# Another order of GpSimd, ScalarE and VectorE around the first six pairs and the gate, with the prefix taken into y by multiply-add

**Profiler page.** One profiled execution on the slowest core, in us unless ns is written; L12 is line 12 of the kernel. 1 busy time (PEld: TensorE's weight loads), 2 busy tenths in 40 slices (PEclk: granted clock), 3 DMA queues, 4 the chain that ended last, 5 costly groups with the idle time before them and its releaser, 6 DMA issues.

```text
span 842.1 us, 11838 instructions; the slowest of 8 cores (836.4 to 842.1 us)
## 1 busy us (share of the span) xinstructions
PE 744.4 (88%) x4168; PEld 628.9 (75%) x4168; DVE 568.6 (68%) x822; ACT 557.1 (66%) x871; POOL 613.1 (73%) x430
## 2 busy tenths in 40 slices
PE   7988746757999999899999989899999998999797
PEld 6767636636788877787887878787888777888685
DVE  4775443423887758787877758578877686877853
ACT  5766543425879585858786857677786777788541
POOL 3359693158698899696997888786988996966600
PEclk9999878867999999999999989899999999999999
DMA  8322111110521233234343432224212413221940
GB/s 234 96 82 73 50 26 62 63 37 16 161 88 51 76 99 91 75 100 126 72 97 70 101 93 63 96 79 134 88 51 76 126 51 104 72 76 55 295 176 12
DMA packets 36570, 75.66 MB, mean 90 GB/s; under 512 B 4512, under 2 KB 5024, under 8 KB 36512
## 3 DMA queue, kind: packets, MB, share of 16 engines
q1 hardware_dynamic: 36512, 74.92, 30.5%
HBM read 74.57 MB, written 0.33 MB: 89 GB/s over the span
## 4 chain that ended last, share of the span: by engine, by line
PE 30%; DVE 28%; ACT 18%; issue 14%; POOL 6%; DMA 2%; SPq 0%; DVEq 0%; ACTq 0%; POOLq 0%
DVE conv L1177 19%; PE proj L1534 12%; PE misc L1488 5%; PE proj L1488 4%; ACT conv L878 4%; ACT decay L928 2%; DVE hs_f L1249 2%; ACT hs_hi L913 2%; PE turn L1647 2%; PE misc L1697 2%; ACT conv L884 2%; PE turn L1645 1%; PE misc L1698 1%; PE misc L1699 1%; DMA g_raw<-in_w 1%
## 5 line engine op out<-in xcount | busy, mean ns | idle before, releaser
L1177 DVE SCALAR_TENSOR_TENSOR conv<-proj,par,conv 128x1023 f32<-128x1023 f32 (+2 forms) x216 | 274.5, 1281 | 90.4 <-ACT conv L878 85.2
L687 POOL TENSOR_TENSOR hs_lo<-hs_f,hs_hi 128x896 fp32r<-128x896 f32 x63 | 135.3, 2150 | 46.7 <-ACT hs_hi L913 46.7
L878 ACT ACTIVATE conv<-proj,par 128x1024 f32<-128x1024 f32 x72 | 86.6, 1203 | 64.3 <-PE proj L1534 34.0
L1249 DVE TENSOR_TENSOR hs_f<-turn,weight 128x512 f32<-128x512 f32 (+1 forms) x128 | 73.7, 617 | 61.3 <-PE turn L1647 60.8
L1534 PE MATMUL proj<-h_hi,w_hi 128*128 128x512 f32 x240 | 99.5, 415 | 12.1 <-DVE conv L1177 6.1
L913 ACT ACTIVATE hs_hi<-hs_f 128x896 fp32r<-128x896 f32 x64 | 60.7, 948 | 65.8 <-DVE hid_dt L1255 65.8
L884 ACT ACTIVATE conv<-conv 128x1024 f32<-128x1024 f32 x72 | 76.1, 1057 | 31.7 <-DVE conv L1177 31.1
L1534 PE MATMUL proj<-h_lo,w_hi 128*128 128x512 f32 x240 | 96.6, 403 | 0.0
L1534 PE MATMUL proj<-t_hi,w_hi 128*128 128x512 f32 x180 | 77.2, 429 | 15.9 <-POOL t_lo L656 9.2
L697 POOL TENSOR_TENSOR g_lo<-g_raw,g_hi 128x512 fp32r<-128x512 f32 x64 | 86.2, 1379 | 0.0
L647 POOL TENSOR_TENSOR w_lo<-w_raw,w_hi 128x768 fp32r<-128x768 f32 x30 | 55.3, 1843 | 33.9 <-ACT w_hi L800 33.8
(11 more groups left out here) (228 smaller groups left out, 1903.5 us busy)
## 6 DMA issues: line engine op xcount, KB each, us to landing
w_raw<-in_w SPq DMA_DIRECT2D x72, 256.0 KB, 3.1
g_raw<-in_w SPq DMA_DIRECT2D x64, 256.0 KB, 3.8
wo_raw<-out_w SPq DMA_DIRECT2D x56, 256.0 KB, 4.1
f_raw<-w_ffn SPq DMA_DIRECT2D x11, 768.0 KB, 15.0
decay<-cs_rows SPq DMA_DIRECT2D x16, 512.0 KB, 4.2
xs<-x SPq DMA_DIRECT2D x4, 512.0 KB, 6.6
w_c<-in_w SPq DMA_DIRECT2D x8, 256.0 KB, 2.7
s_raw<-out_w SPq DMA_DIRECT2D x4, 256.0 KB, 3.3
```

The source lines that it names most:

```text
L687: nc.gpsimd.tensor_tensor(hs_lo[:, p % 2, :, part], hs_f[:, p % 2, :, part], hs_hi[:, p % 2, :, part].bitcast(F32), ALU.subtract).then_inc ...
L878: nc.scalar.activation(conv[:, k % CONV_SLOTS, :], proj[bank_of(k)][:, :], ACT.Identity, scale=tap_col(g, ct, TAPS - 1), bias=bias_col(g, ...
L1177: nc.vector.scalar_tensor_tensor(dst[:, back:], src[:, 0:TOKENS - back], tap_col(g, ct, TAPS - 1 - back), dst[:, back:], ALU.mult, ALU.add)\
L1249: nc.vector.tensor_tensor(per_head(hs_f[:, p % 2, c0:c1, m % 2 * P:m % 2 * P + P], True), src, wt, ALU.mult)
```

**Old kernel.**

- median of 3 runs: 842.86 us (842.8 to 846.64)
- profiled execution: 843.81 us, span of its slowest core 842.1 us
- busy over the span: TensorE 744.4, GpSimd 613.1, VectorE 568.6, ScalarE 557.1 us
- 50 to 130 us: TensorE busy 59.50 of 80 us, granted clock 0.85; GpSimd 65.54
- 130 to 250 us: TensorE busy 92.05 of 120 us, granted clock 0.86; GpSimd 69.78
- 330 to 450 us: TensorE busy 113.35 of 120 us, granted clock 0.99; VectorE 93.80
- 450 to 570 us: TensorE busy 111.89 of 120 us, granted clock 0.94; VectorE 86.23
- 570 to 690 us: TensorE busy 113.23 of 120 us, granted clock 0.99; VectorE 94.26

**Task.**

```python
Y_diag = jnp.einsum('bcijh,bcjhp->bcihp', M, hc)
...
Y_off = jnp.einsum('bclhn,bchpn,bhcl->bclhp', Ch, prev_states, jnp.exp(A_cs))
y = (Y_diag + Y_off).reshape(b, S, H_M, P_M)[:, :s] + D_res
y = y.reshape(b, s, D_INNER)
yg = y * jax.nn.silu(gate)
gsz = D_INNER // G_M
ygr = yg.reshape(b, s, G_M, gsz)
ygr = ygr * jax.lax.rsqrt(jnp.mean(ygr * ygr, axis=-1, keepdims=True) + EPS)
y = ygr.reshape(b, s, D_INNER) * gnorm_w
out = jnp.einsum('bsd,od->bso', y, out_proj_w)
```

**Modification.** A prefix was scaled into a buffer of its own (`y_off`) by one VectorE instruction and added to y by GpSimd. Now VectorE multiplies and adds each head's 64 columns straight into y, in four instructions for a pair of tiles, and GpSimd only multiplies by the gate. The mean square of a group is made on ScalarE, by a scaled Square with its sum and two small additions, and no longer on VectorE. In the first six pairs GpSimd, ScalarE and VectorE run their steps in another order: gating ahead of the second weight split, output splits a phase later, the token parts a pair earlier, the combination for the seventh pair last, mixing ahead of the taps. In all pairs the output splits of phase 5 come last on ScalarE. In the later pairs ScalarE takes the gate silu at the end of the pair that makes the gate, and the squares of y behind the hidden splits; mixing comes ahead of the additions of the output. Declarations that only follow from this are cut from the diff.

```diff
@@ -139,7 +139,8 @@
 
 
 GATE_SPLITS = {1: 0, 3: 1, 5: 2, 7: 3}
-OUT_SPLITS = {2: -1, 3: 0, 5: 1, 8: 2}
+OUT_SPLITS = {2: -1, 4: 0, 8: 2}
+OUT_SPLITS_LATE = {5: 1}
 SPANS = {2: 0, 4: 1, 6: 2, 8: 3}
 DECAYS = {3: 0, 5: 1, 7: 2, 0: -1}
 GATED = {0: -2, 2: -1, 4: 0, 6: 1}
@@ -154,6 +155,8 @@
 
 MISC_JOBS = [job for j in range(DUOS) for slot in "ABCD" for job in jobs(j, slot)]
 MISC_JOBS += [job for job in LAST_JOBS if job[0] in ("prefix", "yt")]
+Y_JOBS = [job for j in range(DUOS) for slot in "CD" for job in jobs(j, slot) if job[0] in ("prefix", "diag")]
+Y_JOBS += [("prefix", PAIRS - 2), ("diag", H2), ("prefix", PAIRS - 1)]
 
 
 def build(nc, x, valid, norm_w, in_w, params, dt_bias, a_log, d_heads, out_w, w_ffn, s_ffn, s_down, out):
...
@@ -700,8 +702,6 @@
                 pool.wait_ge(diag_ready, h + 1)
                 pool.wait_ge(off_ready, 2 * h + 2)
                 yh = y[:, h % 2, :]
-                nc.gpsimd.tensor_tensor(yh, yh, y_off[:, :], ALU.add).then_inc(ysum_ready, 1)
-                pool.wait_ge(ysum_ready, h + 1)
                 pool.wait_ge(gate_ready, h + 1)
                 nc.gpsimd.tensor_tensor(yh, yh, gate[:, h % 2, :], ALU.mult).then_inc(yg_ready, 1)
@@ -725,42 +725,60 @@
                     nc.gpsimd.tensor_tensor(to_end[:, c, :], a_tok[:, c + 1, :],
                                             to_end[:, c + 1, :] if n else a_tok[:, c + 2, :], ALU.add).then_inc(suffix_ready, 1)
 
-            for j in range(DUOS):
-                for k in (2 * j, 2 * j + 1):
-                    if 3 <= k + 2 < 2 * FAST:
-                        split_lo(k + 2)
-                    if k == 1:
-                        suffix_sums()
-                tile_hidden_lo(2 * j - 3)
-                for h in half_of(j, GATED):
-                    gated(h)
-                if j == FAST:
-                    token_lo(3)
-                if FAST <= j + 1 < DUOS:
-                    combine(j + 1)
-                tile_hidden_lo(2 * j - 2)
-                if FAST <= j + 1 < DUOS:
-                    quarters_lo(j + 1)
+            def gate_splits(j):
                 for h in half_of(j, GATE_SPLITS):
                     for t in range(4 * h, 4 * h + 4):
                         gate_lo(t)
-                for h in half_of(j, OUT_SPLITS):
+
+            def out_splits(j):
+                for h in half_of(j, OUT_SPLITS) + half_of(j, OUT_SPLITS_LATE):
                     if h < H1:
                         for t in range(4 * h, 4 * h + 4):
                             split_out_lo(t)
-                for h in half_of(j, ROOTS):
-                    root(h // 2)
+
+            for j in range(FAST):
+                if 3 <= 2 * j + 2 < 2 * FAST:
+                    split_lo(2 * j + 2)
+                for h in half_of(j, GATED):
+                    gated(h)
+                if j == 0:
+                    split_lo(3)
+                    suffix_sums()
+                tile_hidden_lo(2 * j - 2)
+                if 3 < 2 * j + 3 < 2 * FAST:
+                    split_lo(2 * j + 3)
+                gate_splits(j)
+                tile_hidden_lo(2 * j - 1)
                 if j == 1:
                     first_token_sums()
                 elif j == 2:
                     more_token_sums()
                 elif j == 3:
                     fourth_token_sum()
-                elif j == 4:
-                    token_lo(0)
-                    token_lo(1)
-                elif j == 5:
-                    token_lo(2)
+                out_splits(j)
+                if j == 4:
+                    for n in range(3):
+                        token_lo(n)
+                if j == FAST - 1:
+                    combine(FAST)
+                    quarters_lo(FAST)
+
+            for j in range(FAST, DUOS):
+                if j > FAST:
+                    tile_hidden_lo(2 * j - 3)
+                for h in half_of(j, GATED):
+                    gated(h)
+                if j == FAST:
+                    token_lo(3)
+                if j + 1 < DUOS:
+                    combine(j + 1)
+                tile_hidden_lo(2 * j - 2)
+                if j + 1 < DUOS:
+                    quarters_lo(j + 1)
+                gate_splits(j)
+                out_splits(j)
+                for h in half_of(j, ROOTS):
+                    root(h // 2)
 
             tile_hidden_lo(N_TILES - 3)
             for t in range(4 * H1, 4 * H2):
@@ -972,7 +990,15 @@
                     act.wait_ge(sq_ready, h)
                 if h >= 4:
                     act.wait_ge(ms_ready, h // 2 - 1)
-                nc.scalar.activation(sq[:, :], y[:, h % 2, :], ACT.Square, accum_out=half_sq[:, h % 4:h % 4 + 1]).then_inc(sq_ready, 1)
+                mean, other = half_sq[:, h % 4:h % 4 + 1], half_sq[:, (h - 1) % 4:(h - 1) % 4 + 1]
+                nc.scalar.activation(sq[:, :], y[:, h % 2, :], ACT.Square, scale=GROUP_CH ** -0.5, accum_out=mean).then_inc(sq_ready, 1)
+                act.wait_ge(sq_ready, h + 1)
+                if h % 2 == 0:
+                    nc.scalar.activation(mean, mean, ACT.Identity, bias=eps_col).then_inc(sum_sq_ready, 1)
+                else:
+                    act.wait_ge(sum_sq_ready, h // 2 + 1)
+                    act.wait_ge(rstd_ready, h // 2)
+                    nc.scalar.activation(ms_col, mean, ACT.Identity, bias=other).then_inc(ms_ready, 1)
 
             def split_out_hi(t):
                 raw, loaded, count = out_raw(t)
@@ -1005,9 +1031,13 @@
                         gate_silu(n)
                     elif kind == "yt":
                         high_part(n)
-                        square_sum(n)
                     elif kind == "c":
                         c_first_tap(n)
+
+            def squares_of_y(j):
+                for kind, n in jobs(j, "B"):
+                    if kind == "yt":
+                        square_sum(n)
 
             def c_silus(j, slot):
                 for kind, n in jobs(j, slot):
@@ -1019,45 +1049,51 @@
                     for t in range(4 * h, 4 * h + 4):
                         gate_hi(t)
 
-            def out_splits(j):
-                for h in half_of(j, OUT_SPLITS):
+            def out_splits(j, phases):
+                for h in half_of(j, phases):
                     if h < H1:
                         for t in range(4 * h, 4 * h + 4):
                             split_out_hi(t)
 
+            act.wait_ge(consts_ready, 1)
             for j in range(FAST):
-                for k in (2 * j, 2 * j + 1):
-                    if 3 <= k + 2 < 2 * FAST:
-                        split_hi(k + 2)
-                    if k:
-                        silu(k - 1)
-                    if k % 2 == 0:
-                        if j:
-                            behind(j - 1, "C")
-                        for h in half_of(j, DECAYS):
-                            decays(h)
-                    if k >= 3:
-                        tile_high(k - 2)
-                    if k:
-                        first_tap(k)
-                    if k == 1:
-                        c_silus(0, "B")
-                    if k == 2:
-                        tables()
-                        cb_high(0)
-                    if k % 2 == 0:
-                        behind(j, "A")
-                        gate_splits(j)
-                    else:
-                        c_silus(j, "A")
-                        out_splits(j)
-                    if k == 0 or k % 2 and j:
-                        behind(j, "B")
-                    if k % 2 == 0 and j == 4:
-                        for n in range(3):
-                            token_hi(n)
-                for h in half_of(j, SPANS):
-                    spans(h)
+                if 3 <= 2 * j + 2 < 2 * FAST:
+                    split_hi(2 * j + 2)
+                if j:
+                    silu(2 * j - 1)
+                    behind(j - 1, "C")
+                    for h in half_of(j, DECAYS):
+                        decays(h)
+                    if j > 1:
+                        tile_high(2 * j - 2)
+                    first_tap(2 * j)
+                else:
+                    behind(0, "B")
+                if j == 1:
+                    tables()
+                    cb_high(0)
+                behind(j, "A")
+                gate_splits(j)
+                if 3 <= 2 * j + 3 < 2 * FAST:
+                    split_hi(2 * j + 3)
+                c_silus(j, "A")
+                if j:
+                    behind(j, "B")
+                silu(2 * j)
+                if j == 0:
+                    first_tap(1)
+                    c_silus(0, "B")
+                else:
+                    tile_high(2 * j - 1)
+                    for h in half_of(j, SPANS):
+                        spans(h)
+                    first_tap(2 * j + 1)
+                squares_of_y(j)
+                out_splits(j, OUT_SPLITS)
+                out_splits(j, OUT_SPLITS_LATE)
+                if j == 3:
+                    for n in range(3):
+                        token_hi(n)
```

(96 more changed lines are left out.)

**Predicted.** The prediction took TensorE to bound the kernel and the change to act on its waits: 9 + 7 + 4 + 9 - 3 - 6 = 20 us gained, to 823 us, with a range of 807 to 838 us.

**After the run.** New time over old: 0.9342, so faster.

The changed kernel takes 789.14 us (median of 4 runs, 787.57 to 805.17) against 843.61 us for the kernel before: a ratio of 0.9342, 95% interval 0.9309 to 0.9375, which is 55.5 us less. The prediction had 823 us, with 807 as the lower end of its range.

What follows compares the result with a forecast made beforehand.

Steps and rivals of the forecast that it cites:

- the four places: Four TensorE waits in reach: first gated y, diagonal products, first seven-product pair, output projections; 9, 7, 4 and 9 us back.
- 9 us were set against the gain: Costs subtracted from the gain: 3 us for longer VectorE work, 6 us for waits from the new ScalarE and GpSimd orders.
- The mixing ahead of the taps: Diagonal products wait 13.7 us for VectorE's mixing; moving it ahead of a tile's taps was to give 7 us back.
- The gate silu: Six output projections wait 13.1 us for it to free their bank; running it right behind its pair gives 9 us back.
- The discount for a wait that would move on: At the output projections, only 9 us of the 13.1 us wait for the gate silu were counted as given back.
- The seventh pair: First pair with seven products waits 5.9 and 9.2 us for GpSimd; most only changes its name, 4 us of 15.1 back.
- The first gated y: Its transpose waits 11.0 us for GpSimd; gating ahead of the second weight split, with one pass dropped, gives 9 us back.
- 3 for the longer VectorE: In the first six pairs and at the end, VectorE's added multiply-add time costs 3 us.
- 6 for waits that the new orders create: New orders of ScalarE and GpSimd create waits costing 6 us.
- the idle time of 48.6 us ahead of the pair sum absorbs the longer multiply-adds: VectorE idles 1.6 us ahead of each of 30 pair sums, so the added 0.6 us is mostly absorbed there.

**Why the prediction went the right way and missed the size.**

The direction and the four places were right; the size was not. Forecast was a gain of 20 us, measured 55.5 us (789.1 against 843.6). Two steps failed: the matmuls behind a wait, which run at a lower clock, had no term in the sum, and 9 us were set against the gain that on balance did not come. The cause of the outcome is the order in which GpSimd, ScalarE and VectorE serve TensorE, not the new arithmetic: with the old order of the first six pairs put back the changed kernel loses 36.4 us, with the old order of the thirty later pairs 22.7 us, and with the old arithmetic 0.2 us, nothing clear of the intervals, which leave some 4 us. The three sum to 59.3 us, so they are additive within their intervals.

- **The clock had no term at all.** The prediction quoted 0.86 for the first pairs and then added up waits alone. Take core 2, cut at the first product of token sums in the seventh pair. In the stretch up to it the granted clock rose from 0.82 to 0.93, in the later one from 0.97 to 0.99, and TensorE's busy time fell by 9.3 and 14.3 us for the same matmuls. That is 23.6 us of the 58.4 us that the two stretches gave; the idle time gave the other 34.8. So of the 38.4 us beyond the forecast 20, the clock is the larger part. In the first stretch the waits are shown to be what lowers it: with the mixing alone put back the clock there fell back to 0.86. In the later one only 6.0 of the 14.3 us came back with the old order of those pairs, though the idle time rose by 18.4; where the rest comes from stays open.
- **The mixing ahead of the taps was counted as 7 us of 13.7.** The whole wait went. With the mixing of the first six pairs alone put back the kernel took 808.7 us, 17.6 us more. On core 2 TensorE's waits for it were 12.4 us, but its idle time grew by 9.7, since the wait for the first gated y closed in exchange; the other 8.0 us were slower matmuls. Before the change, 16 matmuls of the diagonal products took 3.65 us behind a wait of 4.78 us, and now, without it, 1.90 us, at a granted clock of 0.50 and 1.00.
- **The gate silu was counted as 9 us of 13.1.** With it alone put back, 24.4 us were lost (19 to 29). Cores 4 and 5 set that time; core 2 lost 18.1 us in the later pairs, 12.2 of idle time and 6.0 of slower matmuls, of the 24.4 that all of the old order costs there. The discount for a wait that would move on was wrong here: a new wait of 13.5 us for VectorE's addition did appear, but it is there with and without the old gate silu.
- **The seventh pair was counted as 4 us of 15.1.** This held: the waits went from 15.1 to 11.4 us, and putting GpSimd's old order back in the sixth pair costs 5.7 us. Reordering the same work of an engine that all of it goes through only renames most of such a wait.
- **The first gated y was counted as 9 of 11.0 us.** The wait fell by 6.4 us, to 4.6. It wasn't tried alone. What the order of the first six pairs is worth beyond the mixing and the end of the sixth pair, 36.4 - 17.6 - 5.7 = 13 us, holds this and two waits of 3.7 and 2.7 us that the prediction didn't name; how it divides stays open.
- **9 us were set against the gain, 3 for the longer VectorE and 6 for waits that the new orders create.** The 3 didn't come: with the old arithmetic put back the kernel took 791.8 us, a ratio of 0.9344 beside 0.9342. The reason that the prediction gave, that the idle time of 48.6 us ahead of the pair sum absorbs the longer multiply-adds, is not what the runs show. That idle time is 25.2 us now and 26.0 with the old arithmetic in the new order, and VectorE is not busier than before (566.5 us against 568.6): the prefixes cost it 14.1 us more, and the mean square and shorter times of two other groups gave that back. Of the 6, new waits did come, the 13.5 us for the addition, but waits that the prediction didn't name went in exchange: on core 2 7.5 us for the taps in the later pairs, and the 3.7 and 2.7 above.

**What to carry to other kernels.**

Where TensorE is the bound and its clock drops after waits, price a removed wait in two parts: the idle time that goes with it, and the matmuls behind it at half clock. On core 2 the mixing was worth 9.7 + 8.0 us and the gate silu 12.2 + 6.0. The second part has no fixed ratio to the first: all of the old later order brought 18.4 us of idle time and the same 6.0 of slower matmuls. Look in each engine's program for a short step that frees a bank or feeds a matmul and stands behind long ones that are not yet needed; such a move of a 0.6 us silu gave 18 us on core 2 and some 24 in the kernel's time. Taking 20 us of additions off GpSimd (592.8 us busy instead of 613.1), which did not set the end, gave nothing that could be measured. Discount a wait where the trace shows the same engine's work right behind it, as at the seventh pair, or another engine's result that is only just ready behind it, as the gated y behind the mixing. And look at an engine's whole busy time, and not at one group, before calling it longer.

**What the runs showed of the hardware that was not expected.**

An instruction of VectorE that multiplies and adds 64 columns out of PSUM takes 276 ns where a similar one on 128 columns takes 341 ns. By difference, as an estimate, about 210 ns of it don't depend on the width. Four narrow ones, 1104 ns, cost 2.7 times one scaling of all 256 columns (416 ns). The Trainium skill, "VectorE: DVE Perf Modes", section "The TRN2 errata — SBUF-src ops pay a fixed extra latency per instruction", says that a single large tile pays such a cost once and many small ones pay it each; these instructions read one operand from SBUF and one from PSUM, and the numbers agree in kind.

A single gap of 4.78 us was followed by 16 matmuls at a granted clock of 0.50, though TensorE had been busy 12.75 of the 13.10 us before it, at 1.00. With only the waits for the mixing put back (12.4 us in two gaps) the granted clock of the whole first stretch, some 120 us, fell from 0.93 to 0.86.
